# A gated cross-attention block on one core: the products with the values in bursts over six chunks instead of three

## The chip, the core and the metric

The kernel runs on one core of a Trainium2 chip. A core has a matrix engine (TensorE, PE in the profile, with its weight loads listed apart as PEld), VectorE (DVE), ScalarE (ACT), GpSimd (POOL) and a queue engine (SyncE, SP) that here issues every DMA. The engines run side by side, each in its own program order, and wait for one another on semaphores. The metric is the device time of one execution in microseconds.

## What is computed

The reference, cut to what matters. There are 16 batches of 112 queries by 375 keys, width 256, 16 heads of 16 columns.

```python
qh, kh, vh = heads(layernorm(x) @ Wq.T + bq), heads(ctx @ Wq.T + bq), heads(ctx @ Wq.T + bq)
scores = einsum('bhqd,bhkd->bhqk', qh, kh) / sqrt(16)
scores = where(mask == 0, -1e9, scores)
p = softmax(scores)                                  # over 375 keys
x = x + tanh(g_xattn) * (merge(einsum('bhqk,bhkd->bhqd', p, vh)) @ Wo.T + bo)
x = x + tanh(g_ffn) * int8_product(layernorm(x), rhs)   # row scales by absmax, rounded to int8
```

Keys and values are the same projection, so the kernel makes it once.

## The kernel before

The work is cut into periods, one per batch, and each period into 12 units. A unit n = 12 t + u stands for one tile of transposed scores: four heads (a group g of four) by one chunk c of up to 128 keys. Three chunks and four groups make the 12 units of a batch. Period t does several batches at once: it exponentiates and multiplies out batch t, takes the row maxima of batch t+1, splits the keys and queries of batches t+2 and t+3 into bf16 parts, and finishes batches t-1 and t-2 (output projection, second layer norm, int8 product). Periods run from -3 to 17.

The order is written out by hand. On PE, `period` does in every unit, in this order:

- one or two row products (`rows_ps`, `row_scores`), whose maxima DVE takes (`masked_scores`, line 700); three PSUM banks, so PE may be three rows ahead;
- the four products of the next unit's tile of transposed scores (`st_ps`, `scores_t`), which ACT exponentiates (`p_t`, `exp`, line 548); two banks;
- the small jobs of that unit from the table `JOBS`, through two shared banks `job_ps` in turn; a job waits until the job two before it has been read (`bank_free`);
- the products with the values (`pv`, into `o_ps`) when a burst is due.

The jobs that matter below, by unit: v0 and q8 at 1, m1 and v1 at 2, ot at 3 (transposes the unnormalised output), v2 and xt at 4 (xt transposes the normalised input of batch t+3), nt (transposes attn) and ff at 5, k0 at 6, wo at 7 (output projection), m0 and k1 at 8, qp at 10. xt at unit 4 takes the bank that ot had, so it waits until DVE has made attn out of it.

A call of `pv(n)` is four matmuls of f32, one for each head, each 17 columns wide and placed at its own 32 columns of the array and 32 partitions of `o_ps`. The profile lists two passes for each f32 matmul, so one chunk is 8 passes. `pv(n)` waits for exp(n), and exp(n) waits until the tile of `p_t` that it overwrites has been used, NP_ chunks before. The burst at unit u comes after the jobs of that unit:

```python
if 0 <= n - 1 < UNITS * NB and (n - 1) % KC == KC - 1:
    for m in range(n - KC, n):
        pv(m)
```

With KC = 3 this is at units 0, 3, 6 and 9: 12 matmuls, 24 passes each. The burst at unit 0 holds the last three chunks of the batch before; `o_copy` at unit 1 on ACT waits for it and ot at unit 3 follows.

On DVE, a period is: k_mid, round_rows at unit 0; the statistics at 1, normalise (`y_sb`, line 730) at 3, divide_by_sum (`inv_sum`, `attn`, line 755) at 4, ffn_scale at 6, gated_residual (`x`, line 766) and centre (`mv`, line 775) at 8, with the row maxima in between. On POOL: split_max, k_low (line 905), q_low (line 919), rstd_of_x (lines 950 and 951) at units 0 to 2, split_max at 6, add_up and add_bo at 7, rstd_of_x1 and quant_scale (lines 955 to 974) at 9, k_rest (line 899) at 10, q_rest (line 913) at 11. From period 1 on a flag that is read from memory picks one of two copies of the period loop, with or without the mask in the score tiles; with these inputs it is the one without.

Of the kernel before, what the change touches and what calls it, by code (L numbers as in the profile page):

```python
# [46 lines left out]
def flamingo_gated_block(nc, x, ctx_t, mask, g_xattn, g_ffn, wq_t, bq, wo_t, bo, rhs_t, out):  # L47
    NB, S, D = x.shape
# [7 lines left out]
    KC = KPAD // P  # L56
# [3 lines left out]
    UNITS = NG * KC  # L60
    TERMS = DK * len(Q_PARTS)
    STACK = TERMS + 3
    VW = DK + 1
    NR, NT, NJ, NP_, NB4 = 3, 2, 2, 6, 4
    MB = 4
    assert NB % MB == 0 and NB % 2 == 0

    with ExitStack() as stack_:
# [143 lines left out]
        def jobs_at(t, u):  # L212
            table = FIRST_JOBS if t == START else JOBS
            return [(k, t + lag) for k, lag in table.get(u, []) if 0 <= t + lag < NB] + ONCE_JOBS.get((t, u), [])
# [15 lines left out]
        def has(b):  # L230
            return 0 <= b < NB

        def heads_in(u):
            return range(sum(ROW_HEADS[:u]), sum(ROW_HEADS[:u + 1]))
# [104 lines left out]
        def _(pe):  # L339
            def bank_free(kind, b):  # L340

                i = job_at[(kind, b)]
                if i >= NJ:
                    k, bb = order[i - NJ]
                    pe.wait_ge(s_read[k], bb + 1)
# [83 lines left out]
            def row_scores(b, h):  # L429
                if h == 0:  # L430
                    stacked(pe, s_kst, b, len(K_PARTS))
                    stacked(pe, s_qst, b, len(Q_PARTS))
                r = H * b + h
                if r >= NR:
                    pe.wait_ge(s_max, r - NR + 1)
                mm(rows_ps[r % NR][0:S, 0:KEYS], q_stack[0:TERMS, b % NB4, h % HH, h // HH, :],
                   k_stack[0:TERMS, b % NB4, h % HH, h // HH, 0:KEYS]).then_inc(s_rows, 1)

            def scores_t(n, masked):

                b, g, c = n // UNITS, n % UNITS // KC, n % KC
                if n == 0:
                    pe.wait_ge(s_ones, 48)
                    pe.wait_ge(s_pen, 1)
                if c == 0 and g % 2 == 0:
                    pe.wait_ge(s_mrow[g // 2][b % 2], 16 * (b // 2 + 1))
                if n >= NT:
                    pe.wait_ge(s_p, n - NT + 1)
                tile = st_ps[n % NT]
                if masked:  # L450
                    mm(tile[:, 0:G * S].rearrange("k (j q) -> k j q", j=G), penalty[:, b, c * P:(c + 1) * P],
                       ident_bf[0:S, 0:S].unsqueeze(1).to_broadcast([S, G, S]), True, False)
                for j in range(G):
                    h = G * g + j
                    ins = mm(tile[:, j * S:(j + 1) * S],
                             k_stack[0:STACK, b % NB4, h % HH, h // HH, c * P:(c + 1) * P],
                             q_stack[0:STACK, b % NB4, h % HH, h // HH, :], not masked, not masked or j == G - 1)
                ins.then_inc(s_st, 1)

            def pv(n):  # L460

                b, g, c = n // UNITS, n % UNITS // KC, n % KC
                if n % UNITS == 0:
                    pe.wait_ge(s_read["v2"], b + 1)
                    if b >= 1:
                        pe.wait_ge(s_o, b)
                pe.wait_ge(s_p, n + 1)
                for j in range(G):
                    ins = mm(o_ps[32 * j:32 * j + VW, g * S:(g + 1) * S],
                             v_ones[0:CHUNK[c], b % 4, c, G * g + j, :],  # L470
                             p_t[0:CHUNK[c], n % NP_, j * S:(j + 1) * S], c == 0, c == KC - 1)
                ins.then_inc(s_pv, 1)
# [27 lines left out]
            def period(t, masked):  # L500
                for u in range(UNITS):
                    n = UNITS * t + u
                    if has(t + 1):
                        for h in heads_in(u):
                            row_scores(t + 1, h)
                    if 0 <= n + 1 < UNITS * NB:
                        scores_t(n + 1, masked)
                    for kind, b in jobs_at(t, u):
                        bank_free(kind, b)
                        run[kind](b).then_inc(s_job[kind], 1)  # L510
                    if 0 <= n - 1 < UNITS * NB and (n - 1) % KC == KC - 1:
                        for m in range(n - KC, n):
                            pv(m)

            pe.wait_ge(s_wq, 32)
# [2 lines left out]
            for t in PERIODS:  # L518
                if t < FIRST_BRANCHED:
                    period(t, True)  # L520
            pe.wait_ge(s_flag, 1)
            any_masked = pe.value_load(masked_flag[0:1, 0:1], min_val=0, max_val=1)
            with pe.If(any_masked):
                for t in PERIODS:
                    if t >= FIRST_BRANCHED:
                        period(t, True)
            with pe.Else():
                for t in PERIODS:
                    if t >= FIRST_BRANCHED:
                        period(t, False)  # L530
# [528 lines left out]
```

## Time and profile before

| what | value |
|---|---|
| time, median of 3 runs | 346.04 us (345.46 to 346.16) |
| the profiled execution | 345.57 us |
| its span in the trace | 343.7 us |
| PE busy | 282.4 us, 82% |
| DVE busy | 227.2 us, 66% |
| ACT busy | 186.9 us, 54% |
| POOL busy | 177.3 us, 52% |
| products with the values | 1536 passes of about 259 ns each, overlapping |

The profiled execution is 0.47 us below the median, and lies 1.87 us above its span. The busy shares are means over the whole run. They don't say which engine sets the pace: for that one reads what each engine waited for, and the chain of work.

### The profile page before, as it was taken

The numbers are of one execution on the slowest core, as the hardware profiler recorded it, in microseconds if no ns is written. First come the engines' busy times: TensorE is split into PE (matmuls) and PEld (weight loads), VectorE is DVE, ScalarE is ACT, GpSimd is POOL, SyncE is SP. The second block draws the span as 40 slices with busy tenths as digits, with TensorE's granted clock in tenths as the row PEclk, the third lists the DMA queues.
The fourth block names the chain that finished last, engine by engine and source line by source line (L and its number), as shares of the span: only waits on it lengthen the run. The fifth ranks groups of instructions, "written<-read, shape, count | busy, mean of one in ns | idle before, by whom it ended". The sixth has DMA issues, their size and how long they took to land.

```text
span 343.7 us, 9509 instructions
## 1 busy us (share of the span) xinstructions
PE 282.4 (82%) x3237; PEld 194.9 (57%) x3237; DVE 227.2 (66%) x772; ACT 186.9 (54%) x436; POOL 177.3 (52%) x396
## 2 busy tenths in 40 slices
PE   3574788759989898989897989989898989998851
PEld 2342355447656575756565666656566656666630
DVE  1327398435867778686868676868686867798332
ACT  2522165325757565665757475748474757566600
POOL 3425172412756656565657483939384756535212
PEclk9767699959999999999999999999999999999955
DMA  5679963322352536262615353534435332400100
GB/s 171 177 124 235 286 172 114 91 61 77 90 164 80 146 96 170 61 148 77 176 64 151 104 151 103 144 110 134 120 98 157 85 98 77 132 4 3 30 15 14
DMA packets 37970, 38.76 MB, mean 113 GB/s; under 512 B 17712, under 2 KB 35488, under 8 KB 37920
## 3 DMA queue, kind: packets, MB, share of 16 engines
q1 hardware_dynamic: 37920, 38.12, 41.7%
q8 instruction: 28, 0.46, 0.6%
q14 instruction: 22, 0.18, 0.2%
HBM read 11.57 MB, written 1.84 MB: 39 GB/s over the span
## 4 chain that ended last, share of the span: by engine, by line
issue 29%; POOL 25%; PE 25%; DVE 11%; SPq 3%; DMA 3%; ACT 2%; POOLq 1%; DVEq 0%; ACTq 0%
PE job_ps L348 8%; POOL k_rest L899 6%; PE rows_ps L348 5%; DVE masked_scores L700 4%; PE st_ps L348 4%; PE o_ps L348 3%; SPq L269 3%; POOL final L980 2%; POOL x_bo L943 2%; POOL inv_scale L970 2%; DMA q_stack<-m_t 2%; POOL rstd L958 1%; POOL m_part L927 1%; POOL q_rest L913 1%; POOL var L955 1%
## 5 line engine op out<-in xcount | busy, mean ns | idle before, releaser
L700 DVE CUSTOM_DVE_ANT_0 masked_scores<-rows_ps,penalty 112x375 bf16<-112x375 f32 x256 | 132.4, 544 | 53.2 <-PE rows_ps L348 51.4
L548 ACT ACTIVATE p_t<-st_ps 128x448 f32<-128x448 f32 (+1 forms) x192 | 101.0, 541 | 31.2 <-PE st_ps L348 29.5
L348 PE MATMUL rows_ps<-k_stack,q_stack 96*112 96x375 bf16 x256 | 79.2, 350 | 13.2 <-DVE row_max L700 7.0
L348 PE MATMUL st_ps<-q_stack,k_stack 99*128 99x112 bf16 x768 | 70.0, 214 | 1.7 <-DMA q_stack<-m_t 1.7
L348 PEld LDWEIGHTS st_ps<-q_stack,k_stack 99*128 99x128 bf16 x768 | 58.8, 101 | 19.0 <-DMA q_stack<-m_t 2.7
L348 PE MATMUL job_ps<-ctx_sb,wq_sb 128*128 128x375 f32 x128 | 54.0, 552 | 8.6 <-DMA bq_sb<-bq_in 5.3
L348 PEld LDWEIGHTS rows_ps<-k_stack,q_stack 96*112 96x112 bf16 x256 | 31.3, 132 | 37.6 <-issue 18.1
L348 PE MATMUL o_ps<-p_t,v_ones 128*17 128x112 f32 (+1 forms) x1536 | 50.1, 263 | 0.1
L348 PEld LDWEIGHTS o_ps<-p_t,v_ones 128*17 128x17 f32 (+1 forms) x1536 | 33.4, 98 | 13.3 <-issue 9.2
L556 ACT ACTIVATE k<-job_ps,bq_sb 128x375 f32<-128x375 f32 x32 | 18.4, 574 | 38.8 <-PE job_ps L348 38.8
L348 PEld LDWEIGHTS job_ps<-ctx_sb,wq_sb 128*128 128x128 f32 x128 | 24.5, 211 | 23.5 <-issue 6.9
L899 POOL TENSOR_TENSOR k_rest<-k,k_part 128x750 f32<-128x750 f32 x16 | 25.3, 1584 | 22.1 <-ACT k_part L564 22.1
L927 POOL TENSOR_SCALAR m_part<-row_max 112x8 bf16<-112x8 f32 x32 | 10.5, 329 | 42.2 <-DVE row_max L700 37.9
L573 ACT COPY v_ones<-job_ps 128x256 f32<-128x256 f32 (+1 forms) x48 | 17.5, 366 | 27.1 <-PE job_ps L361 27.1
L955 POOL TENSOR_SCALAR var<-mv 112x1 f32<-112x1 f32 x16 | 5.6, 349 | 48.8 <-DVE mv L775 48.8
L905 POOL TENSOR_TENSOR k_part<-k_rest,k_part 128x750 bf16<-128x750 f32 x16 | 25.0, 1563 | 3.7 <-DVE k_part L709 2.7
L709 DVE CAST k_part<-k_rest 128x750 bf16<-128x750 f32 x16 | 15.0, 940 | 17.3 <-POOL k_rest L899 17.3
L361 PE MATMUL job_ps<-ident,k 128*128 128x128 f32 (+1 forms) x96 | 21.5, 308 | 1.1 <-ACT v_ones L573 0.6
L700 DVE DVE_READ_ACCUMULATOR2_ANT row_max<- 112x1 f32 x256 | 21.0, 82 | 0.0
L368 PE MATMUL job_ps<-ident,y_sb 112*128 112x112 f32 x32 | 6.8, 298 | 15.3 <-DVE attn L755 7.6
L348 PE MATMUL job_ps<-y_t,wq_sb 128*128 128x112 f32 x128 | 17.5, 280 | 1.7 <-ACT y_t L582 1.7
L409 PE MATMUL job_ps<-ident,q_round 112*128 112x112 f32 x32 | 6.6, 289 | 14.4 <-DVE q_round L790 14.4
(91 smaller groups left out, 392.6 us busy)
## 6 DMA issues: line engine op xcount, KB each, us to landing
k_stack<-k_part SPq DMA_DIRECT2D x96, 192.0 KB, 2.9
ctx_sb<-ctx_t_in SPq DMA_DIRECT2D x16, 375.0 KB, 3.6
q_stack<-q_part SPq DMA_DIRECT2D x96, 56.0 KB, 2.4
mask_sb<-mask_in SPq DMA_DIRECT2D x4, 656.2 KB, 8.9
x_sb<-x_in SPq DMA_DIRECT2D x8, 224.0 KB, 4.1
out_dram<-final SPq DMA_DIRECT2D x7, 224.0 KB, 2.4
q_stack<-m_t SPq DMA_DIRECT2D x32, 5.2 KB
wq_sb<-wq_t_in SPq DMA_DIRECT2D x1, 256.0 KB, 2.8
```

The source lines that it names most:

```text
L269: sp.dma_start(dst[i:TERMS:len(parts), b % NB4, :, :, :].rearrange("d h a n -> d (h a n)"), src[:, b % 2, part, :, :].rearrange("p a n -> ...
L348: return nc.tensor.matmul(out_, lhs_t, rhs, start=start, stop=stop, skip_group_check=True)
L361: ins = nc.tensor.transpose(job_bank(f"v{c}", b)[0:CHUNK[c], a * P:(a + 1) * P], k32[:, b % 2, a, c * P:c * P + CHUNK[c]], ident[:, :])
L548: nc.scalar.activation(p_t[0:CHUNK[c], n % NP_, :], st_ps[n % NT][0:CHUNK[c], 0:G * S], ACT.Exp).then_inc(s_p, 1)
L556: nc.scalar.activation(k32[:, b % 2, a, :], job_bank(f"k{a}", b)[:, 0:KEYS], ACT.Identity, bias=bq_sb[:, a:a + 1]).then_inc(s_read[f"k{a}" ...
L573: nc.scalar.copy(v_ones[0:n, b % 4, c, :, 0:DK].rearrange("k (a h) d -> k a h d", a=DC), job_bank(f"v{c}", b)[0:n, 0:D].rearrange("k (a d ...
L700: nc.vector.tensor_tensor_reduce(out=masked_scores[:, r % NR, :], in0=rows_ps[r % NR][0:S, 0:KEYS], in1=penalty[:, b, 0:KEYS], scale=1.0, ...
L709: nc.vector.tensor_copy(k_part[:, b % 2, MID, :, 0:KEYS], k_rest[:, :, :]).then_inc(s_kmid, 1)
L899: nc.gpsimd.tensor_tensor(k_rest[:, :, :], k32[:, b % 2, :, :], k_part[:, b % 2, HI, :, 0:KEYS], ALU.subtract).then_inc(s_krest, 1)
L905: nc.gpsimd.tensor_tensor(k_part[:, b % 2, LO, :, 0:KEYS], k_rest[:, :, :], k_part[:, b % 2, MID, :, 0:KEYS], ALU.subtract).then_inc(s_klo, 1)
L927: nc.gpsimd.tensor_scalar(m_part[:, a, HI, :], row_max[:, b % 2, HH * a:HH * (a + 1)], -1.0, 1.0, ALU.mult, ALU.mult)
L955: settle(nc.gpsimd.tensor_scalar(var2[:, :], mv2[:, 1:2], LN_EPS, 1.0, ALU.add, ALU.mult))
```

## The change

Two lines. The burst is taken whenever n is a multiple of six, over the six chunks before n, and there are eight tiles of probabilities instead of six.

```diff
-    NR, NT, NJ, NP_, NB4 = 3, 2, 2, 6, 4
+    NR, NT, NJ, NP_, NB4, BURST = 3, 2, 2, 8, 4, 6
...
-                    if 0 <= n - 1 < UNITS * NB and (n - 1) % KC == KC - 1:
-                        for m in range(n - KC, n):
+                    if 0 <= n - 1 < UNITS * NB and n % BURST == 0:
+                        for m in range(n - BURST, n):
                             pv(m)
```

Only PE's order changes; the other engines have the same instructions in the same order, and exp(n) waits for pv(n-8) instead of pv(n-6). In the rows below, x12 and x24 count matmuls.

PE in units 3 to 7 of a period, from ot to wo, before:

```order
L389 MATMUL job_ps1<-ident,o_t 112x128 x4
L348 MATMUL o_ps<-p_t,v_ones 17x112 x12
L348 MATMUL rows_ps1<-k_stack,q_stack 112x375
L348 MATMUL st_ps1<-q_stack,k_stack 128x112 x4
L361 MATMUL job_ps0<-ident,k32 119x128 x2
L368 MATMUL job_ps1<-ident,y_sb 128x112 x2
...
L348 MATMUL job_ps0<-ctx_sb,wq_sb 128x375 x2
L348 MATMUL o_ps<-p_t,v_ones 17x112 x12
L348 MATMUL rows_ps1<-k_stack,q_stack 112x375
L348 MATMUL rows_ps2<-k_stack,q_stack 112x375
L348 MATMUL st_ps0<-q_stack,k_stack 128x112 x4
L348 MATMUL job_ps1<-wo_sb,attn_t 112x256 x2
```

The same stretch now:

```order
L389 MATMUL job_ps1<-ident,o_t 112x128 x4
L348 MATMUL rows_ps1<-k_stack,q_stack 112x375
L348 MATMUL st_ps1<-q_stack,k_stack 128x112 x4
L361 MATMUL job_ps0<-ident,k32 119x128 x2
L368 MATMUL job_ps1<-ident,y_sb 128x112 x2
...
L348 MATMUL job_ps0<-ctx_sb,wq_sb 128x375 x2
L348 MATMUL o_ps<-p_t,v_ones 17x112 x24
L348 MATMUL rows_ps0<-k_stack,q_stack 112x375
L348 MATMUL rows_ps1<-k_stack,q_stack 112x375
L348 MATMUL st_ps0<-q_stack,k_stack 128x112 x4
L348 MATMUL job_ps1<-wo_sb,attn_t 112x256 x2
```

The 12 matmuls that stood between ot and xt now stand between xt and wo.

PE in units 8 to 1, from k1 (the projection out of `ctx_sb`) over qp (out of `y_t`) to q8 (line 409), before:

```order
L348 MATMUL job_ps1<-ctx_sb,wq_sb 128x375 x2
L348 MATMUL rows_ps0<-k_stack,q_stack 112x375
L348 MATMUL rows_ps1<-k_stack,q_stack 112x375
L348 MATMUL st_ps0<-q_stack,k_stack 128x112 x4
L348 MATMUL o_ps<-p_t,v_ones 17x112 x12
L348 MATMUL rows_ps2<-k_stack,q_stack 112x375
L348 MATMUL st_ps1<-q_stack,k_stack 128x112 x4
L348 MATMUL job_ps0<-y_t,wq_sb 128x112 x4
...
L348 MATMUL o_ps<-p_t,v_ones 17x112 x12
```

The same stretch now:

```order
L348 MATMUL job_ps1<-ctx_sb,wq_sb 128x375 x2
L348 MATMUL rows_ps0<-k_stack,q_stack 112x375
L348 MATMUL rows_ps1<-k_stack,q_stack 112x375
L348 MATMUL st_ps0<-q_stack,k_stack 128x112 x4
L348 MATMUL rows_ps2<-k_stack,q_stack 112x375
L348 MATMUL st_ps1<-q_stack,k_stack 128x112 x4
L348 MATMUL job_ps0<-y_t,wq_sb 128x112 x4
...
L348 MATMUL o_ps<-p_t,v_ones 17x112 x24
```

The 12 matmuls that stood ahead of qp now stand behind it, joined to those of unit 0.

## Rows read from the trace of the kernel before

**Rows 1.** Who waited for whom, whole run: total us, times, longest us.

```profile
PE job_ps L409 <- DVE q_round L790: 14.4, 15, 4.7
PEld job_ps L368 <- DVE attn L755: 12.5, 11, 1.5
```

**Rows 2.** Timeline, POOL: start, us, what, [idle before it <-releaser]; periods 6 and 7.

```profile
177.42 0.35 POOL L955 TENSOR_SCALAR var<-mv 112x1 f32<-112x1 f32 x1 [3.26 <-DVE mv L775]
...
186.44 0.55 POOL L951 TENSOR_TENSOR rstd<-var,minus_half 112x1 f32<-112x1 f32 x1
```

**Rows 3.** Busy time in that stretch: length, POOL busy, clock, DMA share, GB/s.

```profile
177.40:187.00 9.60, 8.65 (x17) 1.00 0.43 114
```

**Rows 4.** Timeline of all engines after that stretch, period 7, units 3 to 5.

```profile
187.09 0.41 DVE L730 TENSOR_SCALAR y_sb<-x_sb,mv,rstd 112x256 f32<-112x256 f32 x1 [0.41 <-issue]
...
188.19 0.41 PE L368 MATMUL job_ps<-ident,y_sb 112*128 112x112 f32 x2 [0.91 <-DVE attn L755]
...
189.19 0.37 PE L348 MATMUL st_ps<-q_stack,k_stack 99*128 99x112 bf16 x4 [0.43 <-DMA q_stack<-m_t]
```

**Rows 5.** Timeline of all engines in period 6, units 4 to 8.

```profile
170.22 0.41 PE L368 MATMUL job_ps<-ident,y_sb 112*128 112x112 f32 x2 [0.90 <-DVE attn L755]
...
174.39 0.36 PE L348 MATMUL st_ps<-q_stack,k_stack 99*128 99x112 bf16 x4
...
174.59 1.07 PE L348 MATMUL job_ps<-wo_sb,attn_t 128*112 128x256 f32 x4
...
175.70 0.48 DVE L766 SCALAR_TENSOR_TENSOR x<-job_ps,tanh_g,x_bo 112x256 f32<-112x256 f32 x1 [0.25 <-PE job_ps L348]
```

**Rows 6.** Timeline, POOL: the instruction of rows 2 in periods 2, 7, 11 and 12.

```profile
105.58 0.35 POOL L955 TENSOR_SCALAR var<-mv 112x1 f32<-112x1 f32 x1 [3.26 <-DVE mv L775]
...
195.98 0.35 POOL L955 TENSOR_SCALAR var<-mv 112x1 f32<-112x1 f32 x1 [3.87 <-DVE mv L775]
...
267.78 0.35 POOL L955 TENSOR_SCALAR var<-mv 112x1 f32<-112x1 f32 x1 [3.25 <-DVE mv L775]
...
286.07 0.35 POOL L955 TENSOR_SCALAR var<-mv 112x1 f32<-112x1 f32 x1 [3.58 <-DVE mv L775]
```

**Rows 7.** Timeline, PE, the burst at unit 9.

```profile
177.93 0.36 PE L348 MATMUL st_ps<-q_stack,k_stack 99*128 99x112 bf16 x4
178.22 0.77 PE L348 MATMUL o_ps<-p_t,v_ones 128*17 128x112 f32 x24
178.92 0.37 PE L348 MATMUL rows_ps<-k_stack,q_stack 96*112 96x375 bf16 x1
```

**Rows 8.** Timeline, PE, the same burst, cut before its last four passes.

```profile
178.71 0.28 PE L348 MATMUL o_ps<-p_t,v_ones 119*17 119x112 f32 x4
```

**Rows 9.** Timeline, PE's weight loads, the same burst.

```profile
178.22 0.52 PEld L348 LDWEIGHTS o_ps<-p_t,v_ones 128*17 128x17 f32 x24
```

**Rows 10.** Timeline of all engines around the start of period 1.

```profile
72.33 0.53 PE L348 MATMUL rows_ps<-k_stack,q_stack 96*112 96x375 bf16 x1 [6.15 <-issue]
...
73.17 1.32 PE L348 MATMUL o_ps<-p_t,v_ones 128*17 128x112 f32 x24
74.42 0.88 PE L348 MATMUL rows_ps<-k_stack,q_stack 96*112 96x375 bf16 x2
...
79.52 0.42 DVE L755 TENSOR_TENSOR attn<-job_ps,inv_sum 112x256 f32<-112x256 f32 x1
...
80.39 0.36 PE L368 MATMUL job_ps<-ident,y_sb 112*128 112x112 f32 x2
```

**Rows 11.** Busy time there: length, PE, PEld, DVE, ACT, POOL busy, clock, DMA, GB/s.

```profile
75.10:78.50 3.40, 3.40 (x22) 2.71 (x21) 2.44 (x11) 1.81 (x5) 0.75 (x2) 0.50 0.09 22
78.50:82.00 3.50, 3.50 (x52) 2.75 (x51) 2.90 (x12) 1.96 (x6) 0.35 (x2) 0.99 0.65 162
```

**Rows 12.** Timeline of all engines in period 14, units 4 and 5.

```profile
308.20 0.42 DVE L755 TENSOR_TENSOR attn<-job_ps,inv_sum 112x256 f32<-112x256 f32 x1
...
309.05 0.37 PE L396 MATMUL job_ps<-ident,attn 112*128 112x112 f32 x2
```

## The prediction, written before the changed kernel had run

> **What bounds the kernel now.** I read the profile in this order: who waited for whom, the timeline of one period, then the chain of work through several periods.
>
> PE is busy 82% of the span, the most of all engines, and that alone would say that PE sets the pace, and that fewer switches into and out of the value products pay. The waits say otherwise for the steady periods. PE waits for DVE at q8 fifteen times and its weight load waits at xt eleven times [rows 1]: it is stopped twice in each period. So there are two halves. From xt in unit 4 to wo in unit 7 PE is the pace-setter. After it comes a chain that PE is not on.
>
> That chain: wo ends, DVE makes x1 and its statistics, and POOL starts `var` at 177.42 [rows 2]. From there POOL goes without a break through the quantising scale, k_rest, q_rest, the split of the maxima, k_low, q_low and ends with rstd at 186.44 plus 0.55, 187.0 [rows 2]: in 9.60 us it is busy for 8.65, and the rest is the small gaps between dependent instructions [rows 3]. DVE has stood idle for 0.41 us when rstd lets it write y_sb at 187.09; then inv_sum and attn; xt starts at 188.19 after PE has been idle 0.91 [rows 4]. One period earlier xt starts at 170.22 in the same way, wo at 174.59, DVE takes it at 175.70 [rows 5], and POOL's var follows at 177.42. So the loop is xt to var 7.20 us (PE, then DVE), var to xt 10.77 (POOL, then DVE); together 17.97. The stretch from 105.58 to 267.78 is nine such loops [rows 6]; eight take 17.95 on average, one took 18.56 (177.42 to 195.98) [rows 2, 6]. In four periods the view of the chain names an exponential at xt instead of attn; the two end together there, and xt does not use the exponential, so I take it for attn.
>
> The one long loop has a second cause: after xt, the scores of unit 5 wait 0.43 for the DMA of the maxima [rows 4]. The maxima stand in SP's queue behind the issues of the query parts, which took longer there than in the other periods. The loop from 267.78 to 286.07, 18.29 [rows 6], is the same case. This path starts at qp in unit 10, goes over ACT and SP, and usually has some half a microsecond to spare.
>
> **Prices.** A burst of 24 passes starts at 178.22 and the next work at 178.92: 0.70 us [rows 7]. Its last four passes start at 178.71 [rows 8], so 20 passes take 0.49, 24 take 0.59, and 0.11 is the way out. The way in: four score products are followed after 0.20 by other work (174.39 to 174.59) [rows 5], but after 0.29 by the burst (177.93 to 178.22) [rows 7]: 0.09. So a burst removed gives 0.79, a burst doubled costs 0.59, and a merged pair saves 0.20 of PE's time. A burst of 48 passes is nowhere in the trace. Its added 24 cannot be free. From below I bound them by the weight loads, of which the whole 24 take 0.52 us [rows 9]; from above by the four score products, 0.20 for four pairs of load and product, so 1.20 for 24 [rows 5]. I take 0.59, since it is the same work in the same mode.
>
> The Trainium skill, "TensorEngine Tiling (Array Packing)", Key Properties, says that changing the tiling mode drains TensorE, and these bursts are the only work here that is placed in column tiles. By that rule alone half of the 64 ways in and out go; the ways out of 0.11 and in of 0.09 agree that there is such a drain [rows 5, 7, 8].
>
> **Part by part, in a steady period.**
>
> - Unit 3, burst removed (-0.79 on PE). It stood between ot and xt. PE comes to xt 0.79 earlier, but xt waits for attn, attn stands on DVE behind y_sb, and y_sb waits for POOL. PE's idle time there goes from 0.9 to about 1.7. Worth nothing. The cover is POOL's chain, with nothing left of it on PE.
> - Unit 6, burst doubled (+0.59). It stands between k0 and wo, in the half in which PE sets the pace. Behind it in PE's queue are the rows of unit 7, a score tile and wo; DVE waits for the rows and for wo, POOL for DVE. All of it shifts. +0.59 on the loop.
> - Unit 9, burst removed (-0.79), and unit 0, doubled (+0.59). Both stand after wo, in POOL's half. The next wait on PE is q8 (14.4 us over 15 periods [rows 1], the longest ones at the end), for DVE, which waited for POOL's k_rest. Worth nothing, except that qp comes earlier, so the path over SP gains; ACT's exponentials are then in its way, so I take 0.5 of the 0.79.
> - Eight tiles instead of six. exp(n) waits for the chunk eight before. At a burst PE has asked for one tile beyond the burst's last; all six tiles of the burst and two more fit. Nothing waits that didn't.
>
> So the loop becomes 17.95 + 0.59 = 18.54. The path over SP gains 0.59 of slack from the longer loop and 0.5 from qp, which covers what the two long loops lost: 0.61 and 0.34 come back.
>
> **The sum**, against the profiled execution (345.57, span 343.7):
>
> - Start. In period 0 PE is continuously busy from xt to the branch: unit 6 +0.59, unit 9 -0.79, so PE comes out of the branch 0.20 earlier than 72.33 [rows 10]. It then runs at the lower clock until about 78.5 (0.50, then 0.99) [rows 11]. The burst of unit 0 lies there; 24 passes took 73.17 to 74.42, 1.25 [rows 10], so 24 more cost 1.25 x 0.59 / 0.70 = 1.05. Of that, 0.85 of slow work is pushed behind 78.5 and takes half: +0.42 at ot. Then unit 3 goes, but xt follows attn: attn starts at 79.52 + 0.42, takes 0.42, and xt is 0.06 behind it, 80.42, against 80.39 [rows 10]: +0.03. Unit 6: +0.59. Together +0.62 at the first var.
> - Eleven loops, periods 2 to 12: 11 x 0.59 = 6.49, less 0.95 for the two long ones: +5.54.
> - Period 13 has no xt; the DMA of the maxima holds unit 5 and comes 0.5 earlier: +0.59 - 0.5 = +0.09.
> - Period 14: DVE is busy without a break up to attn, whose rows come behind the doubled burst of unit 0. attn moves from 308.20 to 308.79, nt from 309.05 to 309.26 (attn's 0.42 and 0.05) [rows 12]: +0.21, and unit 6 +0.59: +0.80.
> - Period 15: unit 5 waits for the maxima again, which come from DVE and POOL: only unit 6, +0.59. Period 16 has no unit 6.
>
> 0.62 + 5.54 + 0.09 + 0.80 + 0.59 = +7.6. 345.6 + 7.6 = 353.2; the profiled run is 0.5 below the median, so the median becomes **353.7**.
>
> **Rivals.**
>
> *PE sets the pace after all (faster).* If the wait at xt is a matter of PE's own order (the profile puts a wait down to what came last), each of 32 merged pairs gives 0.20: -6.4, 339.6. For it: 82% busy, and the ways in and out are real. The rule of the skill named above gives this case. Against: eleven waits at xt, and DVE's idle 0.41 ahead of y_sb behind an unbroken POOL. Chance 0.12.
>
> *The loop has give (no change).* POOL's instructions are longer in some places than in others for the same size (the split of the maxima), so they seem to suffer from what DVE does beside them. If PE's rows come 0.8 earlier and DVE's work moves away from POOL's, the POOL stretch of 9.6 us could shrink by about the 0.59 that unit 6 adds: 16 x 0 and a start of some tenths: 346. It decides from 6% of the stretch on. Chance 0.09.
>
> *The long burst is dearer than its passes (slower still).* PE would run out of prepared instructions after the first half, and the added 24 passes cost up to 1.20. Sixteen doubled bursts in unit 6 lie on the path, so + 16 x 0.61 = 9.8 on top: 363; half of that 358. Nothing in the trace shows a burst that slows down towards its end [rows 7, 8]. Chance 0.09.
>
> *Forecast*: the burst of unit 6 is on the loop and the removed ones are not. Chance 0.70, by itself 350.5 to 356 (added passes from 0.52 to 0.70, the long loops coming back or not).
>
> *That the change doesn't do what it says* is excluded by the order of instructions.
>
> **How the numbers follow.** The time is the likeliest case, 353.7. For 8 in 10 the range takes in the forecast, the case without change and the near half of the dearer one: 345.5 to 358. Some 0.2% (0.7 us) is what a measurement of this kernel can tell from no change. Faster 0.13, same 0.08, slower 0.79.
>
> **What would show it.** Right: var to var 18.5 in periods 2 to 12, nearly all equal; PE's idle time at xt near 1.7 and at q8 near 0.8; burst to next work 1.29 in unit 6; 7.8 from xt to var, 10.8 from var to xt; the granted clock 1.00 from 78.5 on. Wrong: loops under 17.9 (the first rival), a POOL stretch well below 9.6 (the second), 1.6 or more for a burst (the third). Also wrong if PE's idle 1.7 us at xt pulls its granted clock down, which 0.9 did not [rows 3], or if the clock after the branch comes back at another time than 78.5.

## The result and the profile after

| | before | changed |
|---|---|---|
| time, median of 6 runs | 346.10 us | 370.52 us (368.65 to 372.3) |
| ratio | | 1.071 (95% interval 1.068 to 1.075) |
| profiled execution, span | 345.57, 343.7 us | 371.45, 369.7 us |

The change makes the kernel 7.1% slower. The forecast was slower, by 7.6 us; it is 24.4. Here and below a median is over all runs of a kernel and a ratio over the fast ones alone, so a ratio can differ by up to 0.4% from the quotient of two medians.

The page of the changed kernel has the first sign. Its parts 1 and 2, cut to the busy shares, PE's load and the granted clock in slices of 9.2 us:

```profile
PE 295.2 (80%) x3237; PEld 204.2 (55%) x3237; DVE 225.7 (61%) x772; ACT 186.6 (50%) x436; POOL 176.8 (48%) x396
...
PEclk9876899879999898989898998999898989899885
```

DVE, ACT and POOL did the same work in nearly the same time as before. PE, with the same 3237 passes and fewer changes of mode, was busy for 12.8 us more (295.2 against 282.4). Something made its work slower, and the clock line says what: in the middle of the run, where before every slice had a 9, an 8 comes back again and again.

The waits of [rows 1] (who waited for whom, total us, times, longest us), and between them the wait of PE itself at xt:

```profile
PEld job_ps L368 <- DVE attn L755: 20.3, 12, 2.1
...
PE job_ps L368 <- DVE attn L755: 18.0, 12, 1.9
...
PE job_ps L409 <- DVE q_round L790: 12.5, 14, 4.7
```

The wait of the weight load at xt has grown from 12.5 to 20.3 us. PE's own idle time there is 1.92 us in period 2 and 1.53 to 1.56 in the ten periods after it, where it was 1.28 and 0.90 to 0.91 before; about 1.7 was forecast. The stretch that answers to [rows 4], two views of PE; first its timeline:

```profile
196.40 0.44 PE L361 MATMUL job_ps<-ident,k 128*119 128x128 f32 x2
198.38 0.41 PE L368 MATMUL job_ps<-ident,y_sb 112*128 112x112 f32 x2 [1.54 <-DVE attn L755]
...
200.40 2.77 PE L348 MATMUL job_ps<-ctx_sb,wq_sb 128*128 128x375 f32 x4
203.10 1.73 PE L348 MATMUL o_ps<-p_t,v_ones 128*17 128x112 f32 x48
204.76 0.53 PE L348 MATMUL rows_ps<-k_stack,q_stack 96*112 96x375 bf16 x2
```

and the same stretch in pieces of 2 us (length, PE busy, granted clock, DMA share, GB/s):

```profile
196.00:198.00 2.00, 0.84 (x8) 1.00 0.80 226
198.00:200.00 2.00, 1.41 (x13) 1.00 0.38 97
200.00:202.00 2.00, 1.92 (x8) 0.63 0.80 222
202.00:204.00 2.00, 2.00 (x26) 0.51 0.44 127
204.00:206.00 2.00, 2.00 (x45) 1.00 0.04 8
```

PE stands idle for 1.54 us at xt and is busy for little more than half of the 4 us from 196 to 200. Then the clock is granted at its lower level (0.50 is 1.2 GHz, 1.00 is 2.4) from about 200.5 to 204, some 3.4 us. That is exactly where PE sets the pace: k0's four passes take 2.70 from start to start of the next (203.10 - 200.40), the burst 1.66 (204.76 - 203.10). At full clock they take 1.46 and 1.28, as the timeline of experiment 1 shows.

The loop, by POOL's `var` as in [rows 6], with the first and the last ones:

```profile
88.29 0.35 POOL L955 TENSOR_SCALAR var<-mv 112x1 f32<-112x1 f32 x1 [4.01 <-DVE mv L775]
...
208.16 0.35 POOL L955 TENSOR_SCALAR var<-mv 112x1 f32<-112x1 f32 x1 [5.85 <-DVE mv L775]
...
228.71 0.35 POOL L955 TENSOR_SCALAR var<-mv 112x1 f32<-112x1 f32 x1 [5.92 <-DVE mv L775]
...
247.19 0.35 POOL L955 TENSOR_SCALAR var<-mv 112x1 f32<-112x1 f32 x1 [3.83 <-DVE mv L775]
...
307.34 0.35 POOL L955 TENSOR_SCALAR var<-mv 112x1 f32<-112x1 f32 x1 [5.76 <-DVE mv L775]
325.79 0.35 POOL L955 TENSOR_SCALAR var<-mv 112x1 f32<-112x1 f32 x1 [4.50 <-DVE mv L775]
338.86 0.35 POOL L955 TENSOR_SCALAR var<-mv 112x1 f32<-112x1 f32 x1 [2.83 <-DVE mv L775]
351.71 0.35 POOL L955 TENSOR_SCALAR var<-mv 112x1 f32<-112x1 f32 x1 [2.54 <-DVE mv L775]
```

The loop from 228.71 to 247.19 has no low stretch: 18.48, against 18.54 forecast. The one before it has one: 20.55. Of the eleven loops from 88.29 to 307.34 nine have one and take 19.9 to 20.6. Together they are 219.05, which is 11 x 18.48 and 15.8 more; nine stretches of 3.4 us at half speed lose 9 x 1.7 = 15.3. So the excess in the steady part has the size of the lost clock. The agreement is in the sum only: five of the nine loops are longer by 1.4 to 1.6 us, and the four in which a DMA wait stands behind xt as well (0.21 to 0.57 us) by 1.9 to 2.1. Whether it is the clock, and what pulls it down, is for the experiments.

### The profile page after: what moved, and what is told of

It is laid out like the page before. It is cut to its first block, busy times and chain, and to the rows that moved or that the text cites. A ratio compares the mean times of both kernels' runs of the same rounds, so it can differ in the third digit from the quotient of the medians.

```text
span 369.7 us, 9507 instructions
## 1 busy us (share of the span) xinstructions
PE 295.2 (80%) x3237; PEld 204.2 (55%) x3237; DVE 225.7 (61%) x772; ACT 186.6 (50%) x436; POOL 176.8 (48%) x396
## 4 chain that ended last, share of the span: by engine, by line
issue 33%; POOL 25%; PE 19%; DVE 9%; DMA 7%; SPq 6%; ACT 1%; POOLq 1%; ACTq 0%; DVEq 0%
PE job_ps L348 7%; POOL k_rest L899 4%; SPq L269 4%; PE rows_ps L348 3%; DMA ctx_sb<-ctx_t_in 3%; PE o_ps L348 3%; DVE masked_scores L700 3%; DMA q_stack<-m_t 3%; PE st_ps L348 3%; POOL final L980 3%; POOL inv_scale L970 2%; POOL x_bo L943 2%; POOL m_part L927 2%; POOL rstd L958 2%; POOL q_rest L913 1%
## 5 line engine op out<-in xcount | busy, mean ns | idle before, releaser
L348 PE MATMUL st_ps<-q_stack,k_stack 99*128 99x112 bf16 x768 | 71.1, 216 | 7.3 <-DMA q_stack<-m_t 5.0
L348 PE MATMUL job_ps<-ctx_sb,wq_sb 128*128 128x375 f32 x128 | 66.2, 657 | 7.8 <-DMA bq_sb<-bq_in 4.5
L348 PEld LDWEIGHTS st_ps<-q_stack,k_stack 99*128 99x128 bf16 x768 | 56.9, 101 | 27.7 <-DMA q_stack<-m_t 6.8
L348 PE MATMUL o_ps<-p_t,v_ones 128*17 128x112 f32 (+1 forms) x1536 | 48.1, 278 | 0.0
L348 PEld LDWEIGHTS o_ps<-p_t,v_ones 128*17 128x17 f32 (+1 forms) x1536 | 38.8, 104 | 14.0 <-issue 11.8
L348 PEld LDWEIGHTS job_ps<-ctx_sb,wq_sb 128*128 128x128 f32 x128 | 29.1, 249 | 25.4 <-issue 12.6
L361 PE MATMUL job_ps<-ident,k 128*128 128x128 f32 (+1 forms) x96 | 20.6, 297 | 1.3 <-ACT v_ones L573 0.9
L348 PE MATMUL job_ps<-wo_sb,attn_t 128*112 128x256 f32 x64 | 18.6, 416 | 0.3 <-ACT attn_t L617 0.3
```

The source lines that it names most:

```text
L348: return nc.tensor.matmul(out_, lhs_t, rhs, start=start, stop=stop, skip_group_check=True)
L361: ins = nc.tensor.transpose(job_bank(f"v{c}", b)[0:CHUNK[c], a * P:(a + 1) * P], k32[:, b % 2, a, c * P:c * P + CHUNK[c]], ident[:, :])
```

## The experiments

Two theories stood at the start. **C**: the burst that went out of unit 3 was what filled PE's wait at xt; the longer idle time lets the granted clock fall just before the half in which PE sets the pace. **L**: the long bursts, of 48 passes in column tiles, do it or are slow by themselves. The kernel before ran beside each of three sets (medians 345.5 to 345.6); all medians below are of six runs or more.

### 1. Fill the idle time

```diff
                     for kind, b in jobs_at(t, u):
+                        if kind == "xt" and t >= 1:
+                            for _ in range(24):
+                                mm(o_ps[:, NG * S:NG * S + 64], ident_bf[:, :], ident_bf[:, 0:64])
                         bank_free(kind, b)
```

This is the changed kernel, with work that nobody needs where PE waits. What was expected:

> The changed kernel, with 24 small bf16 products (64 columns, into a corner of o_ps that nobody reads) put in PE's order between v2 and xt from period 1 on, where PE otherwise stands idle for 1.7 us; nothing of the computation is left out. Theory C (the granted clock): the idle time at xt is what lets the clock fall to 0.50 once a period; filled, the clock stays 1.00 from period 1 on, the dips of about 1.7 us each are gone, and what is left is the doubled burst of unit 6 on the loop: 353 to 355 us, loops of 18.5. Theory L (the long burst): bursts of 48 passes pull the clock down or are slow by themselves; the fill changes nothing, 369 to 372.

Measured: 356.31 us, ratio to before 1.028 (1.024 to 1.032). More work on PE makes the changed kernel 14 us faster. The timeline of PE at xt, then the clock over the steady part (length, PE busy, clock, DMA share, GB/s):

```profile
190.77 0.86 PE L348 MATMUL o_ps<-ident_bf 128*128 128x64 bf16 x24
192.47 0.41 PE L368 MATMUL job_ps<-ident,y_sb 112*128 112x112 f32 x2 [0.83 <-DVE attn L758]
...
194.11 1.53 PE L348 MATMUL job_ps<-ctx_sb,wq_sb 128*128 128x375 f32 x4
195.57 1.35 PE L348 MATMUL o_ps<-p_t,v_ones 128*17 128x112 f32 x48
196.85 0.53 PE L348 MATMUL rows_ps<-k_stack,q_stack 96*112 96x375 bf16 x2
```

```profile
100.00:300.00 200.00, 183.26 (x2417) 1.00 0.41 114
```

In the changed kernel the same window reads:

```profile
100.00:300.00 200.00, 176.28 (x2013) 0.93 0.40 110
```

Idle time at xt is back to 0.83, and the clock never falls between 100 and 300 us. The bursts of 48 passes are still there and take 1.28 (195.57 to 196.85). Most loops are 18.47. Theory L falls; what it expected here, 369 to 372, is 13 off. Theory C had the direction and nearly the size: 356.31 is 1.3 above the 353 to 355 that it expected. In the profiled run what is over the sum lies at the ends: the eleven loops of periods 2 to 12 are 5.7 us longer than before, 5.54 forecast, and the clock is also low around 54, 313 and 327 us, where there is no fill.

### 2. One half of the change at a time

Both kernels replace the condition by a table of units and chunks, with eight tiles:

```diff
+    BURSTS = {0: 6, 3: 3, 6: 3}        # merge90; in merge36: {0: 3, 6: 6, 9: 3}
...
-                    if 0 <= n - 1 < UNITS * NB and (n - 1) % KC == KC - 1:
-                        for m in range(n - KC, n):
+                    if 0 <= n - 1 < UNITS * NB and u in BURSTS:
+                        for m in range(n - BURSTS[u], n):
```

Unit 9 joined to unit 0 alone:

> Only one half of the change: the burst of unit 9 joined to that of unit 0 (six chunks there), units 3 and 6 as before, eight tiles of probabilities. Theory C with the prediction's loop: nothing of the loop changes and the idle time at xt stays 0.9, so no dips: 345 to 347. Theory L: a burst of 48 passes stands in every period, so a good part of the 24 us comes: 355 or more.

Measured: 345.93 us, ratio 0.998 (0.995 to 1.002). No change, with a burst of 48 passes in every period. The ways in and out that it saves are worth nothing here. One thing was not as theory C had it: the profiled run (348.07 us) has two low stretches, in periods 7 and 12, with idle times of 0.9 at xt. Experiment 5 shows that they need no long burst.

Unit 3 joined to unit 6 alone:

> Only the other half: the burst of unit 3 joined to that of unit 6, units 9 and 0 as before. Theory C: both the doubled burst on the loop (+0.55 a period) and the idle 1.7 at xt are there, so the dips are too: 366 to 371. Theory L: half of the long bursts, half of the effect: about 358.

Measured: 369.43 us, ratio 1.067 (1.062 to 1.071). All of the loss is in this half, but for a microsecond. This half has both the longer stretch from xt to wo and the longer idle time at xt, so the next experiment takes them apart from the long burst.

### 3. The idle time without any long burst

The burst of unit 3 goes behind xt instead of into unit 6:

```diff
+    BURSTS = {0: (3, 0), 4: (4, 1), 6: (3, 0), 9: (3, 0)}
...
+                        for m in range(n - BURSTS[u][0], n - BURSTS[u][1]):
```

> No long burst at all: bursts of three chunks as before at units 0, 6 and 9, but the one of unit 3 stands behind xt, in unit 4; eight tiles of probabilities. It opens the idle time at xt to 1.7 us, as in the changed kernel. Theory C (idle time lets the granted clock fall): the burst now lies on the loop, 17.95 + 0.79 = 18.74 a period, some 15 periods, +11 to 12, and the dips come too, about 1.7 each in most of the 11 to 15 periods: 366 to 377. If dips need a long burst beside the idle time: 356 to 359 with the clock at 1.00.

Measured: 366.18 us, ratio 1.064 (1.060 to 1.067), 0.2 above the low end of what theory C expected. `var` in three successive periods, and the clock over the steady part:

```profile
168.24 0.35 POOL L956 TENSOR_SCALAR var<-mv 112x1 f32<-112x1 f32 x1 [4.65 <-DVE mv L776]
...
186.95 0.35 POOL L956 TENSOR_SCALAR var<-mv 112x1 f32<-112x1 f32 x1 [3.27 <-DVE mv L776]
...
206.99 0.35 POOL L956 TENSOR_SCALAR var<-mv 112x1 f32<-112x1 f32 x1 [3.63 <-DVE mv L776]
```

```profile
100.00:300.00 200.00, 178.33 (x2036) 0.93 0.40 110
```

A loop without a low stretch is 18.71: the 17.95 of before and 0.79 for the burst, 18.74 expected. The next, with one, is 20.04. Eight of the eleven loops have a low stretch, and each costs 1.3 to 1.5 us, less than the 1.7 expected. PE's idle time at xt is 1.54 and the mean clock 0.93, both as in the changed kernel. So the clock falls where the idle time is, long burst or not.

The same kernel with the fill of experiment 1:

> gap3 (bursts of three chunks, the one of unit 3 behind xt) with the same 24 small products ahead of xt. Theory C: the dips of periods 2 to 12 go, the loop of 18.7 stays: 8 or 9 dips of 1.4 to 1.7 less than gap3's 366.2, so 351 to 356. If the fill helps only by something that has to do with long bursts, it stays at 366.

Measured: 354.95 us, ratio 1.027 (1.023 to 1.031), 11.2 us less than without the fill, and the clock is back:

```profile
100.00:300.00 200.00, 183.36 (x2377) 1.00 0.41 111
```

### 4. The rest of the sum

The fill of experiment 1 from period 0 on, and in periods 13 to 15, which have no xt:

```diff
+                    if 13 <= t < NB and u in (4, 9):
+                        for _ in range(24):
+                            mm(o_ps[:, NG * S:NG * S + 64], ident_bf[:, :], ident_bf[:, 0:64])
```

> The changed kernel with the fill ahead of xt from period 0 on, and in periods 13 to 15, which have no xt, 24 small products each behind the jobs of unit 4 and at the end of unit 9, where bursts used to stand. Theory C with the prediction's sum: the dips that the first fill left (one in period 0, two or three from period 13 on) go as well, 356.3 less 3 or so: 352.5 to 355, the number predicted for the changed kernel. If the sum was too small in the last periods for another reason, it stays at 356.

Measured: 356.93 us, ratio 1.030 (1.025 to 1.035). A miss: not below experiment 1. The clock in its trace (length, PE busy, clock, DMA share, GB/s):

```profile
70.00:84.00 14.00, 10.46 (x110) 0.53 0.21 52
84.00:340.00 256.00, 232.62 (x3286) 1.00 0.37 101
```

The low stretches at the end are gone as meant, the clock is 1.00 from 84 to 340. The one near 54 is still there (a mean clock of 0.83 from 50 to 60, as in experiment 1), so the fill of period 0 did not remove it. And behind the branch the clock stays low until 83.3 in this run, where it had come back at 77.7 in the changed kernel and 78.5 before; its first `var` starts at 91.27, 4.0 later than before, where the forecast had 0.6. So 3.4 of the 4.5 us by which this profiled run is over the sum are in its start; another 1.3 are in two of the eleven loops (19.31 and 19.59). The profiled runs differ in when the clock comes back after the branch, and no experiment here controls it. That part stays open.

### 5. Eight tiles alone

> The kernel before with eight tiles of probabilities instead of six, nothing else. Both theories: no change, 345 to 347, since ACT waits for scores and not for a free tile.

Measured: 344.83 us, ratio 1.000 (0.997 to 1.003). The tiles do nothing by themselves to the time. But the profiled run (347.64 us, the longest of the ten) shows something about the clock. PE in period 7, the clock behind it (length, PE busy, clock, DMA share, GB/s), and the next `var`:

```profile
188.13 0.41 PE L368 MATMUL job_ps<-ident,y_sb 112*128 112x112 f32 x2 [0.89 <-ACT p_t L548]
189.19 0.37 PE L348 MATMUL st_ps<-q_stack,k_stack 99*128 99x112 bf16 x4 [0.49 <-DMA q_stack<-m_t]
```

```profile
189.00:194.00 5.00, 4.81 (x42) 0.66 0.64 174
```

```profile
197.33 0.35 POOL L955 TENSOR_SCALAR var<-mv 112x1 f32<-112x1 f32 x1 [5.28 <-DVE mv L775]
```

With the bursts where they were and 0.89 us of idle time at xt, a low stretch of 3.4 us stands in period 7, and another in period 12, where the DMA wait is 0.24; these loops are 19.94 and 19.85. The same place in the profiled run of the kernel before (0.91 and 0.43 us idle, [rows 4]) kept the clock:

```profile
187.00:193.00 6.00, 4.58 (x50) 1.00 0.61 170
```

So the longer idle time at xt makes falls frequent (nine of eleven periods, eight in gap3), but the kernel before is itself close to them, in the two periods in which a DMA wait comes on top. No run here shows what decided in each single period.

### 6. No burst between xt and wo

If the loop is as forecast, a burst has to go out of the stretch from xt to wo, not into it, and the burst of unit 3 has to stay. Three versions; a pair (7, 1) takes the chunks from n-7 up to n-2, a single 6 those from n-6 up to n-1:

```diff
+    BURSTS = {0: 3, 3: 3, 9: 6}                          # late9,  8 tiles
+    BURSTS = {0: (3, 0), 3: (3, 0), 10: (7, 1)}          # late10, 10 tiles
+    BURSTS = {0: (9, 0), 3: (3, 0)}                      # big0,   12 tiles
```

> Bursts at unit 3 (three chunks), unit 9 (six) and unit 0 (three), none between xt and wo; eight tiles of probabilities. By the prediction's loop the burst of unit 6 comes off it: 17.95 - 0.79 = 17.2 a period, 14 or 15 periods, so 334 to 337, if PE still has idle time to absorb the longer burst of unit 9. Theory C asks that the idle time at xt stays under that of the changed kernel (here about 0.9): no dips. Theory L: the long burst of unit 9 brings dips or is dear, 350 or more. If PE sets the pace after all: 346 - 16 x 0.2 = 343.

Measured: 339.20 us, ratio 0.979 (0.975 to 0.983). Faster, but 2.2 above the 334 to 337 expected. Most loops of its profiled run are 17.20 as forecast; two are longer, 18.27 with a DMA wait of 0.89 behind xt, and 19.88 with such a wait of 0.95 and a low stretch.

> Bursts at unit 3 (three chunks), unit 10 behind qp (the six chunks of units 3 to 8) and unit 0 (three); ten tiles of probabilities. Like late9, but the long burst stands behind qp, so that ACT and POOL get the query projection no later than before. The loop of the prediction, 17.95 - 0.79 = 17.16 a period: 335 to 338, and at most 2 below late9 (339.2). If PE is the pace-setter by now, the same as late9.

Measured: 332.39 us, ratio 0.964 (0.960 to 0.969). The fastest of all, 2.6 below the 335 to 338 expected, and 6.8 below late9 where at most 2 were expected.

> Two bursts per batch like the changed kernel, in other places: three chunks at unit 3, nine at unit 0, none between xt and wo; twelve tiles of probabilities. By the loop 17.16 a period and 334 to 338. Idle time at xt stays about 0.9, as the burst of unit 3 stays; q8 absorbs the longer burst. Theory L (long bursts are dear or pull the clock down): a burst of 72 passes is the longest of all, so 350 or more. If merged bursts save PE time that counts, it is some 3 below late9.

Measured: 336.60 us, ratio 0.974 (0.968 to 0.980). It also has two bursts per batch, one of them of 72 passes, and wins 9 us where the change loses 24. It is 2.6 below late9 and 4.2 above late10, so these runs don't show that merging saves anything; they show where a burst may stand.

Of late10, in the timeline of all engines, one loop with the long burst, xt and wo:

```profile
137.04 0.35 POOL L956 TENSOR_SCALAR var<-mv 112x1 f32<-112x1 f32 x1 [2.42 <-DVE mv L776]
...
139.14 1.35 PE L349 MATMUL o_ps<-p_t,v_ones 128*17 128x112 f32 x48
...
147.74 0.41 PE L369 MATMUL job_ps<-ident,y_sb 112*128 112x112 f32 x2 [0.78 <-DVE attn L756]
...
151.26 1.08 PE L349 MATMUL job_ps<-wo_sb,attn_t 128*112 128x256 f32 x4
...
154.10 0.35 POOL L956 TENSOR_SCALAR var<-mv 112x1 f32<-112x1 f32 x1 [2.42 <-DVE mv L776]
```

17.06 from var to var, 17.16 expected (17.95 - 0.79); late9 has 17.20. xt's idle time is 0.78, and the mean clock from 100 to 270 us is 0.99: here too one loop, of period 6, has a low stretch and takes 19.15. From xt to var it is 6.36, where it was 7.20 before [rows 5]. Of the 13.7 us that the span is shorter than before, the eleven loops give 7.9, the start 1.8 and the end from period 13 on 4.0. Against late9 it is 7.2: 2.0 in the start, 2.8 in the loops, 2.4 in the end. The prediction's loop covers the loops alone; the start and the end are not explained by any run here.

## Why the prediction was wrong

Where the span's 26.0 us lie, by POOL's `var`, against the sum:

| stretch | forecast | measured |
|---|---|---|
| start, up to the first var | +0.62 | +1.04 |
| eleven loops, periods 2 to 12 | +5.54 | +20.23 |
| period 13 | +0.09 | +2.67 |
| period 14 | +0.80 | +0.89 |
| period 15 | +0.59 | +2.00 |
| from there to the end | 0 | -0.83 |
| together | +7.6 | +26.0 |

**The step that failed is the one on unit 3**: "PE's idle time there goes from 0.9 to about 1.7. Worth nothing." The idle time did nearly what was said, 1.54. It was not worth nothing: the granted clock fell to 0.50 for 3.4 us in nine of the eleven periods, and filling the wait (fill24) took 14 us off the change's time. A wait that hides nothing and delays nobody still counts for the granted clock. I had seen that this could be so, and named it at the end as something that would make the prediction wrong, but gave it no rival, no price and no chance. The row beside it was also misread: [rows 3] ends at 187.00, before the wait at xt, and says nothing of the clock behind it. The clock did stay at 1.00 there in the run of before, but not in tiles8 with the same idle time at xt (experiment 5). The price could be had from the rows of before. The same burst took 0.70 at the upper and 1.25 at the lower level [rows 7, 10], and PE is on the loop right after xt: the doubled burst alone, at the lower level, takes 1.28 x 1.25 / 0.70 - 1.28 = 1.0 more, an estimate of 15 us if it fell in each of 15 periods.

Point by point:

- *The loop and what is on it* held. A loop at full clock is 18.48 (18.54 forecast) in the changed kernel, 18.71 (18.74) in gap3, 17.06 and 17.20 (17.16) in late10 and late9. All four use only 0.59 and 0.79 from [rows 5, 7, 8] and the place of the burst. With the clock at 1.00 the eleven loops together held as well: +5.7 in fill24 for +5.54, and +7.8 in gap3fill for 11 x 0.79 - 0.95 = +7.7. In the changed kernel the profile names attn, and never an exponential, at xt in all eleven periods.
- *The price of the doubled burst* held: 1.28 from the burst to the next work, 1.29 forecast. It is no dearer than its passes; the third rival falls.
- *Units 9 and 0 worth nothing* held: merge90, 0.998. The idle time at q8 did not go to 0.8 as forecast, though: it is 0.39 to 0.48, where it was 0.57. *Eight tiles worth nothing* held: 1.000.
- *PE sets the pace, and fewer ways in and out pay*, the first rival, fell: merge90 has 16 merged pairs and gains nothing that can be measured. The Trainium skill, "TensorEngine Tiling (Array Packing)", Key Properties, says that a change of tiling mode drains TensorE. The rows agree, with some 0.2 a pair [rows 5, 7, 8], but on PE's idle side that buys nothing.
- *The loop has give*, the second rival, fell: with the clock at 1.00 the loop is 18.47, not 17.95.
- *The long loops give back 0.95* can't be read off in the changed kernel. In fill24 the loops of periods 7 and 12 are 18.47 and 18.46, so both came back; two others (18.88 and 19.02) are long instead, with a DMA wait behind xt.
- *Period 13*, +0.09 forecast and +2.67 measured: it too has a low stretch (0.57 on average from 320 to 324), and so has period 15 (0.57 from 340 to 344). *Period 14*, without one, was right: +0.89 for +0.80. In fillend, where the clock is 1.00 through all three, they are +0.42, +0.89 and +0.64 for +0.09, +0.80 and +0.59: period 13 was also sized too small.
- *The start*: +1.04 for +0.62, and the small difference is partly luck. PE comes out of the branch at 73.11, where 72.13 was forecast: a low stretch stands before it (0.60 on average from 54 to 58, where before had 1.00). Against that the clock is back at 77.7 rather than 78.5. The forecast took this instant for fixed, and it isn't; fillend's start shows that it can cost another 3 us.

With the fill, which leaves the order of the real work as it is and only takes PE's idle time, the kernel is at 356.3, 2.6 above the number predicted. The loop of the sum was right. The other 14 us are what the clock costs beyond it.

The Trainium skill, "TensorE: Matmul & The Clock Gate", Why this matters for your kernels, warns against idle gaps of PE between bursts of matmuls, since throughput drops after them. This case's traces agree in kind: the clock of 0.50 followed the idle time of 1.54 us, and 24 products that compute nothing brought it back to 1.00. They differ in size, and here the measurement decides: the gaps that it warns of are longer than these.

## What to carry to other kernels

Before calling a wait of PE free, ask what PE does in it: work that hides behind a wait may be what holds PE's clock, and taking it away can slow down the next stretch, in which PE is needed. Where PE alternates between a half that waits and a half that sets the pace, put movable bursts into the waiting half; joining them matters much less than where they stand, and the joined burst in the wrong half cost twice here, by its passes on the loop and by the clock. When a change makes PE's busy time grow with the same number of passes, read the granted clock in pieces of a few microseconds first.

## What the hardware showed that was not expected

- In a kernel that keeps PE busy for 80% of the time, idle times of about 1.5 us at xt and 0.5 at q8 in each period were enough for the granted clock to fall to 0.50 for some 3.4 us in nine of eleven periods. With 0.83 at xt (fill24) it did not fall between 100 and 300 us. Neither value is a limit: two periods with the longer idle time kept the clock, and in tiles8 it fell twice with 0.89 at xt and a DMA wait of 0.24 to 0.49 behind it.
- The fall can come late: PE was idle until 198.38 and the clock went down at about 200.5, when PE had been at work again for 2 us. The delay is not fixed: over the falls of the changed kernel and gap3 it was 0.1 to 2.2 us after xt, while each low stretch lasted 3.4 us.
- 24 bf16 products of 64 columns that nobody reads, 0.86 us of PE in each period, made the changed kernel 14 us faster.
